# Routing weights of a second mixture layer: broadcast by transfers from DRAM in place of a matmul with selector rows

**Trace summary.** The page is one execution under the profiler, slowest core; times in us unless marked ns, Lnnn a source line. Parts: engine busy times, 40 slices in busy tenths (PEclk is TensorE's granted clock), DMA queues, the critical chain, the costliest instruction groups (busy, mean ns, idle before and its releaser), DMA issues.

```text
span 1288.8 us, 21899 instructions
## 1 busy us (share of the span) xinstructions
PE 1148.4 (89%) x6340; PEld 771.6 (60%) x6341; DVE 854.7 (66%) x3042; ACT 689.9 (54%) x1200; POOL 526.2 (41%) x544
## 2 busy tenths in 40 slices
PE   4999998776999988869899978989869999999998
PEld 2666665543666656458888867888744444444443
DVE  6788886797887775984344435555677788755643
ACT  2566654243666653425555535555536666666675
POOL 0000000045777730127777757777277777000000
PEclk9999998886999999769999979999969999999999
DMA  9997000000111122025666646666522222000000
GB/s 303 296 293 282 0 0 1 1 1 31 51 51 53 51 58 57 1 35 187 212 213 216 216 142 204 201 206 200 164 60 57 66 57 66 14 14 1 8 9 17
DMA packets 100116, 131.85 MB, mean 102 GB/s; under 512 B 12847, under 2 KB 62519, under 8 KB 99513
## 3 DMA queue, kind: packets, MB, share of 16 engines
q1 hardware_dynamic: 83550, 97.64, 24.5%
q0 software_dynamic: 16512, 33.59, 9.1%
HBM read 61.97 MB, written 69.21 MB: 102 GB/s over the span
## 4 chain that ended last, share of the span: by engine, by line
PE 70%; DVE 13%; DMA 7%; issue 3%; ACT 3%; SPq 1%; POOL 1%; ACTq 0%; DVEq 0%; POOLq 0%
PE PS L617 7%; PE PS L635 7%; DMA sb_A<-sorted_rows 6%; PE PS L1673 6%; PE PS L1691 5%; PE PS L1521 5%; PE PS L1531 5%; PE PS L1495 5%; PE PS L1514 4%; PE PS L1500 4%; PE PS L1666 3%; PE PS L1682 2%; PE PS L1572 2%; PE PS L1565 2%; PE PS L1506 2%
## 5 line engine op out<-in xcount | busy, mean ns | idle before, releaser
L807 POOL DMA_INDIRECT sb_Y<-sorted_out,sb_POS x256 | 247.7, 968 | 107.7 <-issue 99.2
L793 POOL DMA_INDIRECT sorted_rows<-sb_XR,sb_POS x256 | 245.6, 960 | 80.3 <-issue 80.3
L774 POOL TENSOR_TENSOR sb_A<-sb_A 88x512 f32<-88x512 f32 x16 | 20.3, 1286 | 330.2 <-ACT sb_A L922 330.2
L1673 PE MATMUL PS<-sb_WGU,sb_A 128*128 x768 | 143.0, 330 | 11.7 <-issue 7.0
L479 DVE SCALAR_TENSOR_TENSOR sb_A<-sb_A,PS 128x512 f32<-128x512 f32 x128 | 87.9, 686 | 95.7 <-PE PS L625 84.2
L343 ACT ACTIVATE sb_A<-PS,sb_A 128x512 f32<-128x512 f32 x128 | 87.7, 686 | 102.4 <-PE PS L617 102.3
L635 PE MATMUL PS<-sb_A,sb_RT 128*128 128x512 f32 x256 | 133.3, 602 | 8.3 <-DVE sb_A L479 8.1
L617 PE MATMUL PS<-sb_WGU,sb_RT 128*128 128x512 f32 x256 | 134.1, 606 | 0.0
L964 ACT ACTIVATE sb_A<-PS 128x512 f32<-128x512 f32 x96 | 57.3, 597 | 142.9 <-PE PS L1666 142.9
L1673 PEld LDWEIGHTS PS<-sb_WGU,sb_A 128*128 128x128 f32 x768 | 119.5, 195 | 22.9 <-issue 19.5
L1395 DVE TENSOR_SCALAR sb_A<-PS 128x4 f32<-128x4 f32 x96 | 15.5, 161 | 168.8 <-ACT sb_A L969 159.4
(11 more groups left out here) (252 smaller groups left out, 2136.2 us busy)
## 6 DMA issues: line engine op xcount, KB each, us to landing
sorted_rows<-sb_RT SPq DMA_DIRECT2D x2, 12288.0 KB, 74.8
sb_A<-sorted_rows SPq DMA_DIRECT2D x96, 256.0 KB, 3.7
sorted_out<-sb_A SPq DMA_DIRECT2D x96, 256.0 KB
sb_WGU<-in_wgu SPq DMA_DIRECT2D x1, 5664.0 KB, 60.9
sorted_rows<-sb_XR,sb_POS POOLq DMA_INDIRECT x256
sb_Y<-sorted_out,sb_POS POOLq DMA_INDIRECT x256, 2.6
sb_RW<-in_wd SPq DMA_DIRECT2D x1, 2816.0 KB
out<-sb_X SPq DMA_DIRECT2D x8, 256.0 KB, 2.4
```

The costliest lines, as they stand in the source:

```text
L793: pool.indirect_dma_start(out=xs[c], in_=XR[:, t, :], in_offset=None, out_offset=bass.IndirectOffsetOnAxis(ap=POS[:, b * TOPK + k:b * TOPK ...
L807: pool.indirect_dma_start(out=GBUF[r][:, k * D:(k + 1) * D], out_offset=None, in_=ys[c], in_offset=bass.IndirectOffsetOnAxis(ap=POS[:, b * ...
L1673: ins = mm(gu_bank[r % 2][:, t, 0:1 + 2 * EI], EXT[:, t * P:(t + 1) * P], WGU[:, e[t], :], start=True, stop=True)
```

**Timings so far.**

| what | before |
|---|---|
| median of 3 runs | 1293.94 us (1292.91 to 1298.0) |
| the profiled execution's own time | 1290.65 us |
| its span in the trace | 1288.8 us |
| mean granted TensorE clock, whole span | 0.95 |
| granted clock in the stretches from 970 to 1288.8 us | 1.00 |
| TensorE / VectorE / ScalarE / GpSimd busy, whole span | 89% / 66% / 54% / 41% |
| first `up` of the expert steps | 963.07 us |
| 1012 to 1054 us: TensorE / VectorE / ScalarE busy | 40.12 / 33.76 / 27.03 us of 42.00 |
| DMA share there, and bytes moved | 0.23, 62 GB/s |

**Task.**

```python
def _swiglu(h):
    x_glu = jnp.minimum(h[..., ::2], LIMIT)
    x_lin = jnp.clip(h[..., 1::2], LIMIT, LIMIT)      # constant: LIMIT
    return x_glu * jax.nn.sigmoid(ALPHA * x_glu) * (x_lin + 1.0)
t = x * jax.lax.rsqrt(jnp.mean(x * x, axis=-1, keepdims=True) + EPS) * scale
g = jnp.einsum('bth,eh->bte', t, gate_w) + gate_b
vals, idx = jax.lax.top_k(g, K)                        # K = 4 of E = 16
w = jax.nn.softmax(vals, axis=-1)
route = jnp.sum(jax.nn.one_hot(idx, E, dtype=t.dtype) * w[..., None], axis=-2)
def step(acc, p):
    w1, b1, w2, b2, r = p
    s = _swiglu(jnp.einsum('bth,ih->bti', t, w1) + b1)
    y = jnp.einsum('bti,hi->bth', s, w2) + b2
    return (acc + r[..., None] * y, None)
return x + acc
```

**Change tried.** The weights of a group are transposed in float32 (no split into three terms), copied to SBUF as 16 rows, and stored to a small DRAM tensor. Four transfers per group (four experts each, 128 partitions x 8 KB) read them back with the same source for every partition into `RBC`, which takes the place of first-layer weights that are no longer in use. `weighted` reads its weight from there and not from PSUM. The PSUM banks that `spread` used make four banks for `up`; there are four buffers for the weighted activations, and `down` comes four steps behind `up` in place of three. Several side pieces move by one or two steps (`wT` from step 14 to 12). The selector, its transfers and its cast go away.

```diff
-            def split(r):
-                ga, hib, r48 = t3(small(GSA, r)), HIB[:, slots(r), :], R48[:, slots(r), :, :]
-                S.step(v.tensor_copy(hib, ga))
-                S.step(v.tensor_copy(r48[:, :, 0, :], hib))
-                S.step(v.tensor_tensor(ga, ga, r48[:, :, 0, :], ALU.subtract))
-                S.step(v.tensor_copy(hib, ga))
-                S.step(v.tensor_copy(r48[:, :, 1, :], hib))
-                v.tensor_tensor(r48[:, :, 2, :], ga, r48[:, :, 1, :], ALU.subtract).then_inc(n_r, 1)
...
             def weighted(k):
                 dve.wait_ge(l_sg, k + 3)
-                dve.wait_ge(l_bc, k + 1)
-                dve.wait_ge(l_y, k + 1)
-                v.scalar_tensor_tensor(SX[k % 2], SG[k % 2], (LIMIT + 1.0) / ALPHA, bank(2 + k % 2),
+                if k % 4 == 0:
+                    dve.wait_ge(l_rb[k // 4 % 4], 16 * (k // E1 + 1))
+                if k >= 2:
+                    dve.wait_ge(l_y, k - 1)
+                v.scalar_tensor_tensor(SX[k % 4], SG[k % 2], (LIMIT + 1.0) / ALPHA, RBC[:, k % E1, :],
                                        ALU.mult, ALU.mult).then_inc(l_sx, 1)
...
             def up(j):
-                pe.wait_ge(l_hm, j + 1)
-                mm(bank(j % 2), W1E[:, j % E1, :], cols(TT, j // E1), start=True, stop=True).then_inc(l_h, 1)
-
-            def spread(k):
-                pe.wait_ge(l_sx, k + 1)
-                if k == 0:
-                    pe.wait_ge(l_dve, 1)
-                if k % E1 == 0:
-                    pe.wait_ge(n_rte, k // E1 + 1)
-                mm(bank(2 + k % 2), HOT[:, k % E1 * P:(k % E1 + 1) * P], cols(RTB, k // E1), start=True,
-                   stop=True).then_inc(l_bc, 1)
+                if j >= 2:
+                    pe.wait_ge(l_hm, j - 1)
+                mm(bank(j % 4), W1E[:, j % E1, :], cols(TT, j // E1), start=True, stop=True).then_inc(l_h, 1)
 
             def down(k):
                 g, e = k // E1, k % E1
                 if e == 0:
+                    pe.wait_ge(n_rte, g + 1)
                     if g >= 2:
                         pe.wait_ge(l_fin, g - 1)
-                    mm(bank(4 + g % 2), B2S, cols(RTF, g), start=True, stop=False)
+                    mm(bank(4 + g % 2), B2E, cols(RTF, g), start=True, stop=False)
                 pe.wait_ge(l_sx, k + 3)
-                mm(bank(4 + g % 2), W2E[:, e, :], SX[k % 2], start=False, stop=(e == E1 - 1)).then_inc(l_y, 1)
+                mm(bank(4 + g % 2), W2E[:, e, :], SX[k % 4], start=False, stop=(e == E1 - 1)).then_inc(l_y, 1)
...
-                    if 0 <= j - 2 < NIT:
-                        spread(j - 2)
-                    if 0 <= j - 3 < NIT:
-                        down(j - 3)
+                    if 0 <= j - 4 < NIT:
+                        down(j - 4)
...
-                    if e == 14 and has_r:
+                    if e == 12 and has_r:
                         wT(r)
...
+            def routing(g, part):
+                if g:
+                    sp.wait_ge(l_sx, g * E1 - E1 + 4 * part + 6)
+                src = rt_d[g:g + 1, 4 * part:4 * part + 4, :].rearrange("g e n -> g (e n)").to_broadcast([P, 4 * G * P])
+                sp.dma_start(RBC[:, 4 * part:4 * part + 4, :].rearrange("p e n -> p (e n)"), src).then_inc(l_rb[part], 16)
+
+            for p in range(-2, NGR + 1):
+                if p + 3 < NGR:
+                    sp.wait_ge(n_ct, p + 3)
+                    sp.dma_start(CG[:, :, :], a["ctx"][:, tiles(p + 3), :]).then_inc(l_cg, 16)
+                if 0 <= p < NGR:
+                    routing(p, 3)
+                if p >= 1:
+                    sp.wait_ge(l_fin, p)
+                    sp.dma_start(a["out"][:, tiles(p - 1), :], X[:, tiles(p - 1), :]).then_inc(l_out, 16)
+                if 0 <= p + 1 < NGR:
+                    sp.wait_ge(n_rte, p + 2)
+                    sp.dma_start(rt_d[p + 1], cols(RTF, p + 1)).then_inc(l_rt, 16)
+                    sp.wait_ge(l_rt, 16 * (p + 2))
+                    for part in range(3):
+                        routing(p + 1, part)
```

More of the change, by code:

```diff
@@ L108, in build @@
         Y = Yf[:, :].rearrange("p (b d) -> p b d", b=B)
-        XRF = sb("XR", [P, 3 * E1 * P // 2])
-        XR = XRF[:, 0:TC * D].rearrange("p (t d) -> p t d", t=TC)
+        XR = sb("XR", [P, TC, D])
         WGU = sb("WGU", [P, E, 1 + 2 * EI])
@@ L180, in build @@
         WQT, WKT, WVT1, GW1 = LW[:, 0:32], LW[:, 32:64], LW[:, 64:192], LW[:, 192:208]
-        B2S = LW[0:48, 208:336]
-        HOT = XRF[:, 0:E1 * P // 2].bitcast(BF16)
-        HOTF = XRF[:, E1 * P // 2:3 * E1 * P // 2]
+        B2E = LW[0:E1, 208:336]
+        RBC = RW_[:, :].rearrange("p (e n) -> p e n", e=E1)
         GBUF = [Yf[:, 1024 * i:1024 * (i + 1)] for i in range(4)]
@@ L193, in build @@
         XTL = A1[:, 2048:2560]
-        SX = [A1[:, 3072 + 512 * i:3584 + 512 * i] for i in range(2)]
+        SX = [A1[:, i:i + 512] for i in (3072, 3584, 5120, 5632)]
         AT = A1[:, 4096:4608]
@@ L198, in build @@
         TT, ZB = LB[:, 0:2048], LB[:, 2048:4096]
-        RTF = LB[0:48, 4096:6144]
-        RTB = LB[:, 6144:7168].bitcast(BF16)
+        RTF = LB[0:E1, 4096:6144]
         GL, GO = (LB[:, 7168 + 320 * i:7488 + 320 * i].rearrange("p (t e) -> p t e", t=TC) for i in range(2))
@@ L204, in build @@
         GD, GSA, GSB, GSEL = (LB[:, 7936 + 256 * i:8192 + 256 * i] for i in range(4))
-        R48 = LB[:, 8960:9728].rearrange("p (t j e) -> p t j e", t=TC, j=3)
-        HIB = LB[:, 9728:9856].bitcast(BF16).rearrange("p (t e) -> p t e", t=TC)
         GSUM = LB[:, 9856:9856 + TC]
@@ L210, in build @@
         ys = [nc.dram_tensor(f"sorted_out{c}", [SLOTS * P, D], F32).ap() for c in range(CHUNKS)]
+        rt_d = nc.dram_tensor("routing", [B // G, E1, G * P], F32).ap()
         te_d = nc.dram_tensor("slot_experts", [CHUNKS, SLOTS], I32).ap()
-        ld_c, ld_w, ld_m, ld_r, ld_wgu, ld_wd, ld_l, ld_hot = (sem(n) for n in (
-            "ld_const", "ld_attn", "ld_mlp", "ld_route", "ld_wgu", "ld_wd", "ld_layer2", "ld_hot"))
+        ld_c, ld_w, ld_m, ld_r, ld_wgu, ld_wd, ld_l = (sem(n) for n in (
+            "ld_const", "ld_attn", "ld_mlp", "ld_route", "ld_wgu", "ld_wd", "ld_layer2"))
         zeroed = sem("zeroed")
@@ L239, in build @@
         l_red, l_cg, l_fin, l_out = sem("l2_reduced"), sem("l2_ctx"), sem("l2_final"), sem("l2_stored")
-        l_dve, l_cap = sem("l2_hot"), sem("l2_cap")
+        l_cap, l_rt = sem("l2_cap"), sem("l2_routing_dram")
+        l_rb = [sem(f"l2_routing{i}") for i in range(4)]
         n_k, n_aff, n_xa = sem("l2f_k"), sem("l2r_scale"), sem("l2r_scaled")
-        l_h, l_hm, l_sg, l_sx, l_bc, l_y = (sem("l2_" + n) for n in ("h", "hmin", "glu", "weighted", "bcast", "y"))
+        l_h, l_hm, l_sg, l_sx, l_y = (sem("l2_" + n) for n in ("h", "hmin", "glu", "weighted", "y"))
         n_z, n_t, n_te, n_q, n_qe, n_ct, n_cte, n_kv, n_kpe, n_vpe, n_s, n_se, n_sh, n_o = (sem("l2f_" + n) for n in (
@@ L335, in wT @@
                 act.wait_ge(n_rt, r + 1)
-                nc.scalar.activation(cols(RTF, r), bank(6, 1, 0, 48), ACT.Copy)
-                nc.scalar.activation(cols(RTB[0:48, :], r), bank(6, 1, 0, 48), ACT.Copy).then_inc(n_rte, 1)
+                nc.scalar.activation(cols(RTF, r), bank(6, 1, 0, E1), ACT.Copy).then_inc(n_rte, 1)
             def clamp(j):
@@ L342, in clamp @@
                     act.wait_ge(l_sg, j)
-                nc.scalar.activation(HM[j % 4], bank(j % 2), ACT.Relu, scale=-1.0,
+                nc.scalar.activation(HM[j % 4], bank(j % 4), ACT.Relu, scale=-1.0,
                                      bias=CAP[:, j % E1:j % E1 + 1]).then_inc(l_hm, 1)
@@ L368, in layer2_act @@
                         ctxT(a)
-                    if e == 3:
+                    if e == 3 and has_a:
+                        q(a)
+                    if e == 4:
                         if has_a:
-                            q(a)
+                            k(a)
                         if has_f:
                             sums(f)
-                    if e == 4 and has_a:
-                        k(a)
-                    if e == 5 and has_r:
+                    if e == 6 and has_r:
                         zT(r, p)
@@ L384, in layer2_act @@
                         silus(r)
-                    if e == 15 and has_r:
+                    if e == 13 and has_r:
                         wT(r)
@@ L457, in softmax @@
                 S.step(v.reciprocal(sm, sm))
-                S.step(v.tensor_tensor(t3(ga), t3(ga), sm.unsqueeze(2).to_broadcast([P, G, E1]), ALU.mult))
-            def split(r):
-                ga, hib, r48 = t3(small(GSA, r)), HIB[:, slots(r), :], R48[:, slots(r), :, :]
-                S.step(v.tensor_copy(hib, ga))
-                S.step(v.tensor_copy(r48[:, :, 0, :], hib))
-                S.step(v.tensor_tensor(ga, ga, r48[:, :, 0, :], ALU.subtract))
-                S.step(v.tensor_copy(hib, ga))
-                S.step(v.tensor_copy(r48[:, :, 1, :], hib))
```

(40 more changed lines are left out.)

**Effect.** New time over old: 0.9734, so faster.

The changed kernel takes 1261.13 us, the median of 8 executions (1256.12 to 1264.16), against 1293.91 us (1291.99 to 1300.0): a ratio of 0.9734, with a 95% interval from 0.9708 to 0.976, or 2.7% faster.

What follows compares the result with a forecast made beforehand. The prediction took TensorE to set the second layer's pace. Its terms, 28 for the matmuls + 4 for idle time - 2 for a first wait - 1 for transfers in the way, gave 29 us: 1265 us, range 1250 to 1283.

Steps and rivals of the forecast that it cites:

- TensorE sets the pace: Second layer: TensorE is busy for 40.62 us of a 42.07 us group, clock at 1.00, ahead of VectorE 29.77 and ScalarE 27.04.
- Each of the 128 matmuls is worth 0.22 us, 28 us in all: Second layer's chain up, spread, down: each spread moves the end by 0.22 us; removing 128 gains 28 us.
- A third of TensorE's idle time is gained: Second layer: of 1.45 us per group in which TensorE idles, a third is gained, 4 us in all.
- The early groups: Second layer, while gathers run to 1096.2 us: four groups each 4 us shorter bring the last gathered sum to about 1101.
- the 2 and the 1 taken off: Second layer: 2 us off for the first group's wait for its weights, 1 us off for transfers in the gathers' way.
- The slack of the gathers is nearly used up: Second layer: gathers keep 934.3 to 1096.2 us; the last sum moves from 1115.5 to about 1101, nearly using the slack.
- The transfers land in time: Weight delivery: a 1 MB part takes 6.1 us; part 0 has 12 us for about 9; only the first group waits.
- the strongest way to slower: Broadcast parts at the weight load's rate: four take 44 us and set a group's length, about 1315 us; slower 0.07.

**Why the prediction was right, and where its sum was not.**

The forecast was 1265 us and the kernel takes 1261.13 us; before it took 1293.91. The mechanism was right, and that the number came so close was luck: two errors of about 7 us cancelled. The main cause is that TensorE, which sets the pace of the second layer, no longer runs a broadcast matmul in each of 128 expert steps and in the last four groups hardly waits for VectorE in them (0.2 us of a late group in place of 1.0). From the first `up` to the end the kernel takes 303.9 us in place of 325.9. The second cause lies outside the stage that the forecast looked at. The parts, one by one:

- **TensorE sets the pace: right.** In a late group (no gathered rows to sum) it is busy for 40.61 of 41.6 us before and 36.80 of 37.0 us after. With the two-bank depth of before and the new delivery the kernel took 1264.73 us; with the 128 matmuls put back there as bare work (constant operands, sums that nobody reads) it took 1276.85 us, and late groups went from 37.0 to 40.1 us.
- **"Each of the 128 matmuls is worth 0.22 us, 28 us in all": too much.** Put back as bare work they cost 12.1 us by the medians, and 17.3 us of the time from the first `up` to the end by the profiles (13.5 us of the whole spans). In late groups they cost 3.1 us a group, 0.19 us each; in the second and third group only 0.5 us a group. The forecast took the length of one piece of the chain and multiplied it by all steps, also where another wait was about to take over.
- **"A third of TensorE's idle time is gained": too little where no gathered rows are summed.** Before, 1.0 us of a late group was idle, after 0.2. A late group of the kernel with the bare matmuls takes 40.1 us, that of the kernel before 41.6: 1.5 us for the other work and waits that went with the old delivery; no run separates these (the six small VectorE operations of a group are among them). Together 4.6 us a late group where 4.0 were forecast.
- **The early groups: the step that failed.** The forecast let each of the first four groups be 4 us shorter and held only the gathers against it. The second to fourth became 1.5 to 2.0 us shorter, 40.6 to 40.7 us, the first 0.4. So the first four groups gave 5.6 us where 13 were forecast (16 less the 2 and the 1 taken off), and the last four gave 16.4 where 16 were. The transposes of the weights had moved from step 14 to step 12, where VectorE, busy there with the sums of gathered rows as well, has not finished the softmax. TensorE waited 2.1 us in the second group, and behind the wait its granted clock was 0.51 for 3.34 us, which cost another 1.6 us by estimate; together that is the 3.6 us by which an early group (40.6 us) is longer than a late one (37.0). With the transposes one step later the second group took 37.3 us with the clock at 1.00, and the kernel 1255.07 us. The forecast had seen that the transposes now come right behind the softmax, but put no more than a kept wait on it, and no clock.
- **"The slack of the gathers is nearly used up": right, but not yet a limit.** The last tile was summed at 1101.0 us, with no wait for a gather. That is the time that was forecast, by luck: of the 14.5 us by which it came earlier, the first `up` brought 7.6 and the shorter groups only 6.9. Nor did the gathers keep their times: they ran from 927.3 to 1093.6 us. In the kernel with later transposes VectorE waited 7.6 us for gathers in the fourth group, which took 44.0 us: that, and a wait of 1.7 us left in the third group, is why the cure of the early groups brought 5.4 us and not 14.
- **"The transfers land in time": right.** A part took 7.5 us in the median and at most 11.5 (6.1 forecast; the row it was read from gives 6.2). The 2 us taken off for a wait of the first group did not come: in the profile VectorE waited for no part. With 28 of the 32 parts and seven stores left out the kernel took 1259.98 us and its groups kept their lengths, so the strongest way to slower, transfers that set a group's length and 1315 us, is excluded.
- **What the forecast left out.** The selector's four 256 KB transfers went away too. They had run in the second expert chunk, whose TensorE waits for its own loads. That chunk takes 174.3 us after and 180.4 before; with the four transfers and their cast put back it took 180.1 us and the kernel 1269.31. The five kernels without these transfers lie within 1.4 us of each other in this chunk.

By the profiles the 29.6 us are then 22.0 in the second layer from its first `up`, 6.1 in the second expert chunk, and 1.5 ahead of that and between. The forecast came out close because about 7 us too much in the layer (29 for 22) stood against about 7 too little outside it.

What stays open: why the expert stage begins at anything from 566.4 to 573.2 us in the profiles of these kernels, though no experiment edited the instructions ahead of it. In the kernel with the selector's transfers put back it begins 6.8 us later than in the changed kernel, and its second layer is 2.9 us shorter, all of it in the first group, whose granted clock is 0.97 in place of 0.90. So its 8.2 us in the medians are no measure of the transfers alone, and only the length of the chunk is taken as shown there. In the changed kernel with two banks the clock fell behind only two of four equal waits; which waits it follows is open too. Nor was it tried whether the fourth group reaches 37 us with faster gathers.

The 0.22 us by which one `spread` matmul (bf16, 512 columns) moves the end of the chain agree with the page "TensorE: Matmul & The Clock Gate" of the Trainium skill, Part 1, which has back-to-back matmuls of 512 columns 215.7 ns apart at full clock. That length was nearly right (0.19 us where it was measured alone in late groups); the number of steps in which it counts was not.

**What to carry to other kernels.**

Where an engine is busy for 97% of a stage, work taken off it is gained, but price it group by group: the next wait may be less than its length away, as here in half of the groups. When side work is moved to an earlier step, look up when its input is ready in the busiest group, not in the mean one. And when a change removes a constant, look also at where that constant was loaded: here 1 MB in a stage that waits for its loads was worth 5.8 us, nearly as much as the removed matmuls of two late groups (6.2).

**What the runs showed of the hardware.**

- A gap of 2.13 us in TensorE's matmuls, in a stream that was otherwise dense, was followed by 3.34 us at a granted clock of 0.51, in which a pair of 128x512 float32 matmuls took 1.91 us in place of 1.02. Such a gap does not always do this: with two banks, gaps of 2.14 us before 993.7 us and 2.13 us before 1114.1 us were followed by 1.00, those of 2.14 us before 1032.7 and 1073.4 us by 0.62 and 0.64 over 3.9 and 4.5 us. Behind shorter gaps (1.55 us before the change, 1.72 us with later transposes) it was 1.00. With more work in the steps (the bare matmuls put back) the clock stayed at 0.99 over the same four groups and the time grew by only 4.5 us for 64 matmuls.
- A 1 MB transfer that reads the same 8 KB of DRAM for each of 128 partitions landed in 4.2 to 11.5 us. Beside 61 GB/s of other traffic in an early group it brought the total to 167 GB/s and lengthened nothing.
- Four transfers of 256 KB, spread over two thirds of a stage that waits for loads of the same size, lengthened the stage by 5.8 us (180.1 in place of 174.3).
